# A graph layer and a mixture of experts on one core: the last pages reordered, the combination beside the tail, and the inputs laid out anew

**Profile.** The page is one execution under the profiler, slowest core; times in us unless marked ns, Lnnn a source line. Parts: engine busy times, 40 slices in busy tenths (PEclk is TensorE's granted clock), DMA queues, the critical chain, the costliest instruction groups (busy, mean ns, idle before and its releaser), DMA issues.

```text
span 1628.6 us, 32676 instructions
## 1 busy us (share of the span) xinstructions
PE 1289.7 (79%) x8412; PEld 1159.9 (71%) x8412; DVE 858.7 (53%) x3792; ACT 307.0 (19%) x907; POOL 1046.8 (64%) x1082
## 2 busy tenths in 40 slices
PE   3777787787789999898998899999898989994000
PEld 1346676676788898898898888888888879994000
DVE  5633655555645565555565565556555531112888
ACT  3320000000012121121121122111121133441000
POOL 3447777777777777777777777777777600003775
PEclk9898787887889999999999999999999999997555
DMA  4564444444577778777777777787776769996776
GB/s 133 180 205 132 127 135 124 127 143 130 160 227 256 251 252 257 248 245 236 268 251 260 236 243 257 251 251 254 252 248 226 240 216 389 390 380 249 251 247 194
DMA packets 192309, 371.50 MB, mean 228 GB/s; under 512 B 43842, under 2 KB 117496, under 8 KB 192120
## 3 DMA queue, kind: packets, MB, share of 16 engines
q0 software_dynamic: 49728, 135.86, 27.9%
q10 hardware_dynamic: 59748, 129.81, 23.3%
q1 hardware_dynamic: 82644, 103.66, 18.6%
HBM read 300.38 MB, written 68.40 MB: 226 GB/s over the span
## 4 chain that ended last, share of the span: by engine, by line
POOL 33%; PE 32%; issue 18%; DVE 7%; DVEq 4%; DMA 2%; POOLq 1%; SPq 1%; ACT 1%; ACTq 0%; PEld 0%; PEldq 0%
POOL rows_all L596 25%; PE bank L1482 8%; PE bank L1493 8%; PE bank L1394 5%; PE bank L1438 4%; POOL disp_d L614 3%; POOL xnT_all L636 3%; PE bank L1335 3%; PE bank L1300 2%; POOL rows_r L604 2%; DVEq L383 1%; PE bank L1435 1%; DVE xnT_all L1275 1%; POOLq L383 1%; DMA rows_r<-xn_d,idx_r 1%
## 5 line engine op out<-in xcount | busy, mean ns | idle before, releaser
L596 POOL DMA_INDIRECT rows_all<-xn_d,idx_h x784 | 756.9, 965 | 254.7 <-issue 236.2
L1394 PE MATMUL bank<-hot_all,rows_all 128*128 128x128 f32 x3136 | 404.0, 283 | 30.0 <-DMA rows_all<-xn_d,idx_h 25.7
L1394 PEld LDWEIGHTS bank<-hot_all,rows_all 128*128 128x128 f32 x3136 | 377.4, 195 | 43.2 <-DMA rows_all<-xn_d,idx_h 23.0
L1482 PE MATMUL bank<-xdT,w_all 128*128 128x128 f32 x1808 | 228.0, 281 | 0.0
L1041 DVE SCALAR_TENSOR_TENSOR hot_all<-iota_n,dw_h 128x128 f32<-128x128 f32 x784 | 218.4, 346 | 5.7 <-issue 0.5
L1482 PEld LDWEIGHTS bank<-xdT,w_all 128*128 128x128 f32 x1808 | 219.1, 198 | 0.1
L636 POOL DMA_INDIRECT xnT_all<-y_d,slot_all x98 | 98.0, 1000 | 187.8 <-DMA y_d<-yo 158.3
L1493 PE MATMUL bank<-w_all,hT_all 128*128 128x256 f32 x904 | 214.1, 380 | 0.7 <-DVE yo L1199 0.6
L1438 PE MATMUL bank<-bas,zts 128*128 128x256 f32 x784 | 192.2, 402 | 0.0
L1438 PEld LDWEIGHTS bank<-bas,zts 128*128 128x128 f32 x784 | 162.0, 207 | 25.8
L1493 PEld LDWEIGHTS bank<-w_all,hT_all 128*128 128x128 f32 x904 | 163.6, 191 | 18.4 <-issue 1.2
(11 more groups left out here) (215 smaller groups left out, 1339.8 us busy)
## 6 DMA issues: line engine op xcount, KB each, us to landing
w_all<-w_in ACTq DMA_DIRECT2D x74, 640.0 KB, 5.8
w_all<-w_in ACTq DMA_DIRECT2D x76, 514.0 KB
w_all<-w_in SPq DMA_DIRECT2D x39, 640.0 KB, 5.9
w_all<-w_in SPq DMA_DIRECT2D x37, 514.0 KB
rows_all<-xn_d,idx_h POOLq DMA_INDIRECT x784, 3.5
pair_d<-pair ACTq DMA_DIRECT2D x49, 256.0 KB, 2.5
xnT_all<-pair_d SPq DMA_DIRECT2D x49, 256.0 KB, 4.0
disp_d<-zeros SPq DMA_DIRECT2D x46, 256.0 KB
```

The source lines that it names most:

```text
L596: g.indirect_dma_start(out=rows[k], out_offset=None, in_=xn_d, in_offset=bass.IndirectOffsetOnAxis(ap=idx_h[t % IDX_RING][:, k:k + 1], axi ...
L1394: last = mm(windowed(h, at), rows_[:, h * P:(h + 1) * P], hot_.rearrange("p (b n) -> p b n", b=BASES), start=start, stop=stop, skip_group_ ...
L1482: last = mm(h_p[s % 2][:, f * P:(f + 1) * P], w1_s[s % RING][:, k * FF + f * P:k * FF + (f + 1) * P], xdT[s % RING][:, k, :], start=(k == ...
```

**Starting point.**

| | before |
|---|---|
| median of 3 runs (lowest to highest) | 1628.25 (1628.13 to 1631.71) |
| the profiled execution, its own time | 1630.43 |
| span in the profile | 1628.6 |
| busy: PE, DVE, ACT, POOL | 1289.7, 858.7, 307.0, 1046.8 |
| moved by DMA | 371.50 MB, mean 228 GB/s |

**Task.**

```python
# x: (6250, 256); 106250 edges (src, dst sorted by dst), a relation of 8 and a weight for each
W = jnp.einsum('rb,bio->rio', w_comp, weight)              # 4 bases, 256 x 256
msg = jnp.einsum('ni,rio->nro', layernorm(x), W)[src, etypes] * norm
agg = segment_sum(msg, dst, 6250)
x = x + relu(agg + layernorm(x) @ loop_weight + h_bias)
z = layernorm(x)
topk_vals, topk_idx = top_k(z @ gate_w + gate_b, 2)        # 16 experts, 2 for each node
topk_w = softmax(topk_vals)
h = relu(z @ w1 + b1)                                      # 256 -> 512, the chosen experts only
moe = sum(topk_w * (h @ w2 + b2))                          # 512 -> 256
y = z + moe
out = x + ((y - mean(y)) / sqrt(var(y) + 1e-5) * gamma + beta)
```

**Patch.**

- Inputs: the host lays out x, the edges and the constants so that each SBUF tensor is filled by one transfer with long runs; the edge lists come already turned, so PE no longer transposes them. x is loaded at once into the place where its transpose will lie and normalised there (5 tiles of a group on ACT, 2 on GpSimd, before 3 and 4), stored from there, and its transpose then written over it.
- Weights of the edges: two relations go into the two halves of the partitions, so there are 8 masks instead of 16, and each of the 56 matmuls has 256 columns instead of 512.
- The saved pair of rows is gone from DRAM: the residual x stays in SBUF in the place of the transpose, and the normalised row is got back from it in the combination (mean and scale drop out or are put into the weights). The results of the steps are written over their own pages.
- Tail: the 16 open pages come first (steps 74 to 89), then the closed ones. From step 90 on, the bias b2 is added by a matmul with one row and ACT copies the result out, so DVE is free.
- Combination: gathers start in the tail, each tile waiting for the step that wrote its last page, into 20 pairs of buffers (before 8). DVE works on groups of seven tiles, takes the root by three Newton steps on itself (before: ACT), and the output goes out in one transfer for a group.

```diff
-PASSES = [range(0, 4), range(4, GROUPS)]
+HALF = P // 2
+BLOCKS = CHUNKS_PAD // HALF
+PASSES = [range(0, 8), range(8, BLOCKS)]
+RELPAIRS = RELS // 2
+CONST_COLS = BASES * 2 * D + 2 * D + 2 * EXPERTS + 3 * D + EXPERTS
...
-X_RING = 3
-ACT_TILES = 3
+ACT_TILES = 5
...
-E_BUFS = 8
+E_BUFS = 20
+E_TILES = 7
+GUESS = 0x5F3759DF - (1 << 22) - (1 << 31)
+
+
+MIXED_STEPS = 2 * (TILES + 2 - MIX_FROM)
+
+OPEN_END = MIXED_STEPS + EXPERTS
...
+STORED_BEHIND = 2
+SEEN_STORED = MIXED_STEPS - RING - STORED_BEHIND
+
+
+def w2_count(s):
+
+    return 16 * (s // RING + 1) + 16 * len([n for n in range(s % RING, s + 1, RING) if n >= OPEN_END])
...
-        xin = [rows_all[:, 0:X_TILES, :], rows_all[:, X_TILES:2 * X_TILES, :],
-               hot_flat[:, 0:X_TILES * D].rearrange("p (t d) -> p t d", d=D)]
+        xin = [xnT_all[:, t, :, :].rearrange("p k n -> p (k n)") for t in range(TILES)]
...
-        pr_e = [late[:, i * 6 * D:i * 6 * D + 2 * D] for i in range(E_BUFS)]
-        y_e = [[late[:, (i * 6 + 2 + k) * D:(i * 6 + 3 + k) * D] for k in range(2)] for i in range(E_BUFS)]
-        acc_e = [late[:, (i * 6 + 4) * D:(i * 6 + 5) * D] for i in range(E_BUFS)]
-        o_e = [late[:, (i * 6 + 5) * D:(i * 6 + 6) * D] for i in range(E_BUFS)]
+
+        weight_s = w2_all[:, 0:BLOCKS * P].rearrange("p (k c) -> p k c", c=P)
+        kind_s = w2_all[:, BLOCKS * P:2 * BLOCKS * P].bitcast(I32).rearrange("p (k c) -> p k c", c=P)
+        dst_s = hT_flat[:, 0:CHUNKS_PAD].bitcast(I32)
+
+        res = [xnT_all[:, t, :, :].rearrange("p k n -> p (k n)") for t in range(TILES)]
+        y_e = [[rows_all[:, 2 * i + k, :] for k in range(2)] for i in range(ROUNDS)]
+        y_e += [[hot_flat[:, (2 * i + k) * D:(2 * i + k + 1) * D] for k in range(2)] for i in range(ROUNDS // 2)]
+        dw_flat = dw_all[:, :, :].rearrange("p f c -> p (f c)")
+        y_e += [[dw_flat[:, (2 * i + k) * D:(2 * i + k + 1) * D] for k in range(2)] for i in range(E_BUFS - len(y_e))]
+        keep_q = dw_all[0:1, 0, 0:EXPERTS * TILES].rearrange("p (e t) -> p e t", t=TILES)
+        last_q = dw_all[0:1, 1, 0:EXPERTS * TILES].rearrange("p (e t) -> p e t", t=TILES)
...
+            sp.dma_start(dst_i[:, :, :].rearrange("p g c -> p (g c)"), dst_n).then_inc(edges_loaded, 16)
+            sp.dma_start(dst_s, dst_t).then_inc(edges_loaded, 16)
+            sp.dma_start(w2_all[:, BLOCKS * P:2 * BLOCKS * P].bitcast(I32), kind_n).then_inc(kinds_loaded, 16)
+            sp.dma_start(w2_all[:, 0:BLOCKS * P], weight_n).then_inc(kinds_loaded, 16)
+            sp.dma_start(idx_all[:, :], src_t).then_inc(src_loaded, 16)
 
             def store_xn(g):
                 sp.wait_ge(xn_act, ACT_TILES * (g + 1))
                 sp.wait_ge(xn_pool, POOL_TILES * (g + 1))
                 sp.dma_start(xn_d[g * X_TILES * P:(g + 1) * X_TILES * P, :].rearrange("(t p) d -> p t d", p=P),
-                             xin[g % X_RING]).then_inc(xn_stored[g % X_RING], 16)
-
-            store_xn(0)
-            store_xn(1)
-            for g in range(X_RING, X_GROUPS):
-                load_x(g)
-                store_xn(g - 1)
-            store_xn(X_GROUPS - 1)
-            sp.dma_start(bas[:, :, :, :].rearrange("p b k o -> p (b k) o"),
-                         basis.rearrange("b (k p) o -> p (b k) o", p=P)).then_inc(const_loaded, 16)
-            sp.dma_start(lw[:, :, :], loop_w.rearrange("(k p) o -> p k o", p=P)).then_inc(const_loaded, 16)
-            sp.dma_start(gw[:, :, :], gate_w.rearrange("(k p) e -> p k e", p=P)).then_inc(const_loaded, 16)
-            sp.dma_start(hb[:, :], h_bias.rearrange("(a o) -> a o", a=1).to_broadcast([P, D])
-                         ).then_inc(const_loaded, 16)
-            sp.dma_start(gb[:, :], gate_b.rearrange("(a o) -> a o", a=1).to_broadcast([P, EXPERTS])
-                         ).then_inc(const_loaded, 16)
-            sp.dma_start(gam[:, :], gamma.rearrange("(a o) -> a o", a=1).to_broadcast([P, D])
-                         ).then_inc(const_loaded, 16)
-            sp.dma_start(bet[:, :], beta.rearrange("(a o) -> a o", a=1).to_broadcast([P, D])
-                         ).then_inc(const_loaded, 16)
+                             xnT_all[:, g * X_TILES:(g + 1) * X_TILES, :, :].rearrange("p t k n -> p t (k n)")
+                             ).then_inc(xn_stored[g], 16)
+
+            for g in range(X_GROUPS - 1):
+                store_xn(g)
...
+            def note_stored(n):
+
+                sp.wait_ge(yo_stored[n % RING], 16 * (n // RING + 1))
+                sp.nop(nofuse=True).then_inc(steps_stored, 1)
...
-                if s < STEPS:
+                if s < OPEN_END:
                     sp.dma_start(w2_s[s % RING], w2_cat[bass.ds(expert_of(s), P), :]).then_inc(w2_loaded[s % RING], 16)
-                sp.dma_start(y_d[bass.ds(row_of(s - RING), P), :], yo[s % RING][:, :]).then_inc(yo_stored[s % RING], 16)
+                elif s < STEPS:
+                    sp.dma_start(w2_s[s % RING][:, 0:4 * D], w2_cat[bass.ds(expert_of(s), P), 0:4 * D]
+                                 ).then_inc(w2_loaded[s % RING], 16)
+                    sp.dma_start(w2_s[s % RING][0:1, 4 * D:5 * D], w2_cat[bass.ds(expert_of(s), 1), 4 * D:5 * D]
+                                 ).then_inc(w2_loaded[s % RING], 16)
+                sp.dma_start(disp_d[bass.ds(row_of(s - RING), P), :], yo[s % RING][:, :]).then_inc(yo_stored[s % RING], 16)
                 if s + 2 < STEPS:
                     sp.wait_ge(hT_ready, s)
                     sp.dma_start(w1_s[(s + 2) % RING], w1_cat[bass.ds(expert_of(s + 2), P), :]
                                  ).then_inc(w1_loaded[(s + 2) % RING], 16)
-
-            sp.wait_ge(agg_done, TILES)
-            sp.wait_ge(pair_stored, 16 * TILES)
-            for t in range(E_BUFS):
-                load_pair(t)
-            for t in range(TILES):
-                i = t % E_BUFS
-                sp.wait_ge(o_ready, t + 1)
-                for at, n in x_rows(t):
-                    sp.dma_start(out[t * P + at:t * P + at + n, :], o_e[i][at:at + n, :]).then_inc(o_stored[i], 16)
-                if t + E_BUFS < TILES:
-                    load_pair(t + E_BUFS)
-            for i in range(E_BUFS):
-                n = sum(len(x_rows(t)) for t in range(i, TILES, E_BUFS))
-                sp.wait_ge(o_stored[i], 16 * n)
+                note_stored(s - RING - STORED_BEHIND)
...
+            for a in range(0, TILES - 1, E_TILES):
+                n = min(E_TILES, TILES - 1 - a)
+                sp.wait_ge(o_ready, a + n)
+                sp.dma_start(out[a * P:(a + n) * P, :].rearrange("(t p) d -> p t d", p=P),
+                             xnT_all[:, a:a + n, :, :].rearrange("p t k n -> p t (k n)")).then_inc(o_stored, 16)
...
-                    pool.wait_ge(mixed, t - E_BUFS + 1)
+                    pool.wait_ge(o_ready, t - E_BUFS + 1)
+                stored = pool.value_load(stored_t[0:1, TILES - 1 - t:TILES - t], min_val=1, max_val=STEPS - SEEN_STORED)
+                pool.wait_ge(steps_stored, stored)
+                pool.nop(nofuse=True)
                 for k in range(2):
                     g.indirect_dma_start(
-                        out=y_e[i][k], out_offset=None, in_=y_d,
+                        out=y_e[i][k], out_offset=None, in_=disp_d,
                         in_offset=bass.IndirectOffsetOnAxis(ap=slot_all[:, 2 * t + k:2 * t + k + 1], axis=0),
                     ).then_inc(y_loaded[i], 16)
...
-            for i in range(RING):
-                pool.wait_ge(yo_stored[i], 16 * len(range(i, STEPS, RING)))
-            pool.wait_ge(trash_zeroed, 16)
-            pool.wait_ge(slots_ready, TILES)
+            for p in range(ROUNDS):
+                pool.wait_ge(round_free[p], TILES + 1)
+            for k in range(2):
+                pool.wait_ge(sent[k], 16 * TILES)
+            pool.wait_ge(ends_known, 1)
             for t in range(TILES):
                 gather_y(t)
...
-            for n in range(X_RING):
-                act.dma_start(xin[n], x[n * X_TILES * P:(n + 1) * X_TILES * P, :].rearrange("(t p) d -> p t d", p=P)
-                              ).then_inc(x_loaded[n], 16)
+            for n in range(X_GROUPS):
+                act.dma_start(xnT_all[:, n * X_TILES:(n + 1) * X_TILES, :, :].rearrange("p t k n -> p (t k n)"),
+                              x[:, n * X_TILES * D:(n + 1) * X_TILES * D]).then_inc(x_loaded[n], 16)
                 if n == 0:
-                    act.dma_start(comp_s[:, :], comp.rearrange("(a r) b -> a (r b)", a=1).to_broadcast(
-                        [P, RELS * BASES])).then_inc(comp_loaded, 16)
+                    act.dma_start(comp_s[:, :, :].rearrange("p j b -> p (j b)"), comp_p).then_inc(comp_loaded, 16)
+            act.dma_start(const_s[:, :], const).then_inc(const_loaded, 16)
...
+            for j in range(RELPAIRS):
                 for b in range(BASES):
-                    last = s_.activation(scaled[r][:, b * P:(b + 1) * P], ident[:, :], ACT.Copy,
```

(252 more changed lines are left out.)

348 lines of the change are left out of this document (133 added, 215 removed).

**Estimate beforehand.** DVE was taken to bound the end: its work ends at 1573 us and the last output lands at 1577; less 38 for the prologue and 3 for missing stores gives 1536 us, range 1508 to 1568.

**After the run.** Change in run time: -4.2%.

The changed kernel takes 1560.41 us (median of 4 runs, 1557.78 to 1565.1) against 1629.46 us of the kernel before on the same chip: a ratio of 0.9578 (95% interval 0.9551 to 0.9605), or 69 us less. The profiled execution has a span of 1559.6 us.

What follows compares the result with a forecast made beforehand.

Steps and rivals of the forecast that it cites:

- the bound of the last 143 us (DVE): End of the kernel: once the combination overlaps the tail, DVE bounds the end, with PE ending its tail before that.
- The prologue's saving: Before the first gather: it starts near 70 us instead of 107.7, 38 us saved; x, its store and DVE's statistics remain.
- DVE's start: Combination: DVE begins once step 89 is out, at 1402 us, pushed to 1415 by 40 gathers.
- DVE's work: Combination: 2.8 us for each tile and about 3 us for each group's root, 158 us in all, ending at 1573.
- the 87% of the forecast: Combination of the kernel before, 1485 to 1628 us: DVE was said to be 87% busy with PE idle.
- PE's busy time in the prologue: Prologue: half the columns and no turning of edges take about 30 us from PE.
- the missing stores: Main loop, paced by GpSimd and PE: hands on the prologue's saving and gains 3 us from missing stores of pairs.
- the end of step 89: Tail: 17.5 steps of 3.7 us behind 1337 us put it at 1402, before any delay by gathers.
- Contention: Tail, DMA full at 390 GB/s: 40 gathers push step 89 by some 13 us, all 98 delay PE's tail by 33.
- the last output: End of the combination: it lands 4 us after DVE ends at 1573 us, so at 1577.

**Why the time came out 24 us above the forecast.**

The kernel fell from 1629.5 to 1560.4 us, where 1536 us was forecast with a range of 1508 to 1568. The direction was right, and so was the bound of the last 143 us (DVE). The prologue's saving came out 12 us too large and DVE's start 27 us too early; DVE's work, forecast 20 us too long, made up for part of that. That the time still fell within the range is in part luck: the second of these errors was one of mechanism, and the third hid most of it.

**The main cause.** The time fell because the combination now runs beside the tail. It had been wholly behind it, 143 us with PE idle and DVE busy for 115 of them (81%; the 87% of the forecast is that of the 40 us from 1520 on). Its first gather now starts 82.3 us into the tail, because each tile waits only for the last page it may need and the 16 open pages are worked off first. With the combination held back until the last page was stored, and the rest of the change in place, the kernel took 1650.6 us, 90 us more and 19 us more than before the change. With the overlap allowed but the open pages behind the closed ones, it took 1635.5 us. So neither the overlap nor the order is worth anything alone. The reason: 10 of the 16 experts get fewer than 128 rows (counted from the reference's choice) and never close a page, and the kernel makes every tile wait for every expert's page. As the closed pages are 92, the last open page is step 89 in the new order and step 107 in the old one; GpSimd waited 91.4 us for its count in the new order and 170.6 us in the old one.

**The prologue, forecast 38 us shorter, measured 25.7.** The first gather starts at 82.0 instead of 107.7 us. Two parts of the reason were off. PE's busy time in the prologue fell by 23 us (66.8 to 43.6), not by 30. Half the columns did halve a product at the same granted clock: 12 records of its instructions (two to a product) took 2.76 us at a clock of 1.00 of full speed (0.23 us each), where before 18 had taken 7.89 us, also at 1.00 (0.44 each). But another 12 took 5.22 us at a granted clock of 0.54, close to the lower of its two levels (1.2 GHz of 2.4), after PE had stood idle from 56.8 to 61.0 and from 64.0 to 66.3 us. With a group of 16 that took 5.19 us at 0.67 instead of 3.7, this puts some 4 us on the chain (an estimate from these four lengths). And the forecast said that with PE and GpSimd relieved only x, its store and the statistics remain. No single one holds the start: with x loaded only three groups ahead, the 15.5 us wait for the first store went from the chain and the first gather started at 79.2 us; with a quarter of the masks it started at 81.3 us. How early it would start with both edits at once stays open.

**The main loop was to hand the saving on and give 3 us more for the missing stores.** It hands it on whole, 1229.1 and 1230.0 us from the first gather to the tail. The 3 us were not there, though the DMA's rate in it fell from 217 to 205 GB/s: DMA did not pace it.

**DVE's start, forecast 78 us behind the first step of the tail, measured 104.6.** This is the step that missed most, and its reason was wrong, not only its size. The forecast let DVE begin at the moment at which step 89 was out, with 40 gathers already issued beside the steps ahead of it, and added 13 us for their contention. It put the way from the page to DVE (store, count, gathers, landing) at nothing. In the trace PE needs 68.6 us to the end of step 89 (forecast 65). There is no gather ahead of it, since the very first one waits for this page: GpSimd is released 13.8 us behind, as SP sends the page off at 1383.6 us and counts it two of its own steps further on, and then 14 gathers and their landing take 22.3 us more. So DVE is idle and waits for GpSimd, which waits for SP's count. With the page counted one step earlier the first gather came only 1.0 us earlier of the 4.5, and the time did not change (1561.4 us): SP then waited for stores to land, 30.5 us in all over the tail, and sent the page of step 89 off 3.4 us later.

**Contention, forecast to push step 89 by 13 us, and the tail by 33 with all gathers.** It did not happen. Ahead of step 89 there were no gathers that could have pushed it. Behind it: from 1410 to 1470 us PE ran 368 matmuls with the gathers beside it and 369 with the combination held back, while DMA moved 391 and 290 GB/s. The tail had room by then for two reasons: the bias rows had left its loads (512 KB instead of 640), and PE's step had grown from 3.73 to 4.55 us. At the old length of a step its transfers alone would have asked for some 352 GB/s (an estimate: 1281 KB of weights and rows in 3.73 us) and the gathers for 101 more, so the longer step made the larger part of the room; whether the gathers would have slowed the tail without it was not tested. PE's tail did grow, to 172 us from 148.6, and 19 of these 23 us are the bias product's: from step 90 on a step takes 4.55 us, with or without gathers, and there are 23 of them. They cost nothing here, since PE ends at 1484 us, 75.6 us ahead of the end.

**DVE's work, forecast 158 us, measured 138.5.** The forecast multiplied the mean lengths of the operations, 0.48 and 0.42 us. Where operations on different tiles follow each other, the chain counts only what each adds, about 0.40 and 0.34 us, and a group of seven tiles takes 20.1 us instead of 22.6. Another 2.4 us are work on the first group that ran before DVE's last wait. Leaving out the addition of beta (49 operations, 0.34 us each in the chain, 16.7 us) made the kernel 12 us shorter, and its span 14.4: DVE is the bound, but the gathers follow close, and with less DVE work the last ones released it (DVE waited 2.2 us there). The Trainium skill, "VectorE: DVE Perf Modes", section "The DRAIN you can't avoid", says that an instruction that is not held starts ahead of the end of the one in front; the trace agrees, with 5 operations of 0.48 us adding 1.98 us.

The sum with the measured terms: 1312.0 to the first step of the tail (forecast 1296), 104.6 (78), 138.5 (158) and 4.5 for the last output (4) give 1559.6 us (1536).

**What to carry to other kernels.**

When work is moved beside a stage, ask first what its very first piece needs and when that is known to the engine that waits, through every store and counter: here one wait, 91 us long, set when the last stage began, and the order of the producer's work was worth 75 us. Price an engine's stretch by what each operation adds to the chain and not by its mean length. An added cost may be free where its engine ends early: 19 us on PE did not reach the end. An engine that is left idle in between may do its next work at a lower granted clock (PE for 5 us here, twice as slow), so price such work at both clocks.

**What the runs showed of the hardware.**

The same product took twice as long at the lower granted clock: 12 records of 128x256 needed 5.22 us at 0.54 and 2.76 us at 1.00, within 7 us of each other.

A product with one row in the contraction and 256 columns took as long as a full one. Groups of PE and its weight loads in the changed kernel, 1394 to 1470 us:

```profile
L1500 PEld LDWEIGHTS bank<-w_all,hT_all 128*128 128x128 f32 x131 | 23.5, 189 | 8.2 <-issue 5.6
L1498 PEld LDWEIGHTS bank<-w_all,ones 1*128 1x128 f32 x34 | 5.0, 182 | 2.0
```
```profile
L1500 PE MATMUL bank<-w_all,hT_all 128*128 128x256 f32 x131 | 33.0, 392 | 0.0
L1498 PE MATMUL bank<-w_all,ones 1*128 1x256 f32 x34 | 11.8, 426 | 0.0
```

The Trainium skill, "TensorE: Matmul & The Clock Gate", section "LDWEIGHTS (loading the stationary operand)", says that a weight load's time goes by its columns and not by the contraction; the trace agrees, 182 ns for one row and 189 ns for 128.

A gather of the changed kernel landed 5.5 us after its issue (median), with 360 to 390 GB/s beside it in the tail. With the combination held back until the tail was over it was 2.9 us, at the same 0.95 us on GpSimd. In the changed kernel DVE waited for gathers at the first group only; after that they came early enough, into 20 pairs of buffers.
